# Two graph-attention layers: steps of the guard at slots relative to each unit, the scores turned a slot behind the maxima, no bias where the layer has none

### Which function is being tuned?

```python
def gat(x, adj, W, a_src, a_dst, b):          # per graph; b only in layer 0
    h = (x @ W) per head                      # [8, 1024, 64]
    s = h . a_src (+ b);  d = h . a_dst       # [8, 1024] each
    e = leaky_relu(s[:, :, None] + d[:, None, :], 0.2)
    att = softmax(where(adj > 0, e, -inf), axis=-1)
    out = att @ h                             # layer 0: relu of it
```

### Which lines change?

The guard's steps are no longer at the same slots in every unit. `ENDS` holds a first slot for the unit during which they run (40 in unit 0, 46 in units 1 and 2), and `STEPS` the distances from it. In unit 0 all steps thus come six slots earlier, except the turn of the scores (`TURN_S`), which goes from slot 46 to 41; in units 1 and 2 only that turn moves, from 46 to 47, the other steps stay. Unit 0's own guard, ahead of the slots, keeps its place. DVE takes the maxima of the target scores ahead of the bias, no longer adds the zero bias in layer 1, and PE's turn of layer 1's scores waits for their copies instead of for that addition.

```diff
-        score_b = sb("score_b", [P, 2, H], fp32)
+        score_b = sb("score_b", [P, 1, H], fp32)
...
-        GUARD_A, TURN_S, COPY_S, GUARD_T, GUARD_B, GUARD_TOP, GUARD_C, EXPS = 46, 46, 47, 48, 49, 50, 51, 53
-        FACTORS = 54
+        ENDS = [40, 46, 46]
+        GUARD_A, TURN_S, COPY_S, GUARD_T, GUARD_B, GUARD_TOP, GUARD_C, EXPS, FACTORS = range(9)
+        STEPS = [0, 1, 1, 2, 3, 4, 5, 7, 8]
+
+        def end_step(u, step, s):
+            return s == ENDS[u] + STEPS[step]
...
-                        if prep and s == GUARD_A:
+                        if prep and end_step(u, GUARD_A, s):
                             guard_a(u + 1)
...
-                bias = score_b[:, layer(u):layer(u) + 1, :].to_broadcast([P, T, H])
+                nc.vector.tensor_reduce(d_max[:, 0:H], d.rearrange("p t h -> p h t"), AX.X, ALU.max)\
+                  .then_inc(guard, 1)
+                if layer(u):
+                    return
+                bias = score_b[:, :, :].to_broadcast([P, T, H])
                 if u == 0:
                     nc.vector.tensor_tensor(s_parts[:, :, 0:H], s, bias, ALU.add)
                 nc.vector.tensor_tensor(s, s, bias, ALU.add).then_inc(sT_made, 1)
-                nc.vector.tensor_reduce(d_max[:, 0:H], d.rearrange("p t h -> p h t"), AX.X, ALU.max)\
-                  .then_inc(guard, 1)
...
-            nc.vector.memset(s_parts[:, :, :], 0.0)
-            nc.vector.memset(score_b[:, 1, :], 0.0).then_inc(consts, 1)
+            nc.vector.memset(s_parts[:, :, :], 0.0).then_inc(consts, 1)
...
             def turn_s(u):
 
-                pe.wait_ge(sT_made, u + 4 if u else 1)
+                if layer(u):
+                    pe.wait_ge(low_copied, T * (u + 1))
+                else:
+                    pe.wait_ge(sT_made, u + 4 if u else 1)
...
-                        if s == TURN_S:
+                        if end_step(u, TURN_S, s):
                             for c in misc_free:
                                 wait(pe, *c)
                             turn_s(u + 1)
-                        if s == GUARD_T:
+                        if end_step(u, GUARD_T, s):
                             pe.wait_ge(turned_copied, u + 2)
                             guard_turn(u + 1)
-                        if s == GUARD_TOP:
+                        if end_step(u, GUARD_TOP, s):
                             guard_spread(u + 1)
                             misc_free = [(guard, G_ARGS * (u + 1) + G_TOP)]
```

More of the change, by code:

```diff
@@ L665, in _ @@
                         s = T * h + it
-                        if prep and s == EXPS:
+                        if prep and end_step(u, EXPS, s):
                             exponentials(u + 1)
@@ L1041, in _ @@
                             read_squares(1, job(X_SUM, s))
-                        if prep and s == GUARD_A:
+                        if prep and end_step(u, GUARD_A, s):
                             guard_a(u + 1)
-                        if prep and s == GUARD_B:
+                        if prep and end_step(u, GUARD_B, s):
                             guard_b(u + 1)
-                        if prep and s == GUARD_TOP:
+                        if prep and end_step(u, GUARD_TOP, s):
                             guard_top(u + 1)
-                        if prep and s == GUARD_C:
+                        if prep and end_step(u, GUARD_C, s):
                             guard_c(u + 1)
-                        if prep and s == COPY_S:
+                        if prep and end_step(u, COPY_S, s):
                             copy_turned(u + 1)
-                        if prep and s == FACTORS:
+                        if prep and end_step(u, FACTORS, s):
                             scale_factors(u + 1)
```

### What does the profiler show before the change?

One profiled execution on the slowest core, in us unless ns is written; L12 is line 12 of the kernel. 1 busy time (PEld: TensorE's weight loads), 2 busy tenths in 40 slices (PEclk: granted clock), 3 DMA queues, 4 the chain that ended last, 5 costly groups with the idle time before them and its releaser, 6 DMA issues.

```text
span 504.9 us, 20257 instructions; the slowest of 8 cores (500.3 to 505.0 us)
## 1 busy us (share of the span) xinstructions
PE 441.4 (87%) x8955; PEld 411.6 (82%) x8956; DVE 403.1 (80%) x832; ACT 373.1 (74%) x500; POOL 179.5 (36%) x285
## 2 busy tenths in 40 slices
PE   2997689999997988899979999999979999878670
PEld 2876578999987987789969999999969999878670
DVE  0457647767798789687987998788979997999994
ACT  3236486767684897999957788999857888999504
POOL 0006313321332433444422545345313525555213
PEclk9989598999998899999999999999989999989895
DMA  7930996310202612011004111110012112420004
GB/s 223 317 140 33 301 329 221 76 69 30 84 4 46 254 61 71 3 43 46 3 1 133 45 45 44 44 45 3 3 33 102 45 44 89 126 86 3 3 3 166
DMA packets 16023, 43.14 MB, mean 85 GB/s; under 512 B 1856, under 2 KB 4544, under 8 KB 15680
## 3 DMA queue, kind: packets, MB, share of 16 engines
q1 hardware_dynamic: 15504, 41.78, 25.3%
q10 hardware_dynamic: 432, 0.07, 0.1%
HBM read 37.39 MB, written 4.46 MB: 83 GB/s over the span
## 4 chain that ended last, share of the span: by engine, by line
PE 50%; DVE 27%; issue 10%; ACT 7%; DMA 3%; POOL 2%; ACTq 0%; DVEq 0%; POOLq 0%
PE acc L1090 26%; PE wide L1126 9%; DVE neg L845 5%; PE wide L1113 4%; PE misc L1113 4%; DVE xs L932 3%; ACT neg L537 3%; DVE total L879 2%; DVE far L870 2%; ACT xT L537 2%; DMA att_blocks<-in_A 2%; PE acc L1126 2%; DVE o L905 1%; DVE pos L852 1%; DVE y_parts L858 1%
## 5 line engine op out<-in xcount | busy, mean ns | idle before, releaser
L537 ACT ACTIVATE neg<-rows,sd 128x1024 fp8e4<-128x1024 f32 x168 | 182.2, 1141 | 3.5 <-DMA rows<-s_home 3.5
L1090 PE MATMUL acc<-y_parts,pos 128*128 128x65 f16 x2816 | 124.1, 197 | 19.1 <-DVE y_parts L858 13.6
L1090 PEld LDWEIGHTS acc<-y_parts,pos 128*128 128x128 fp8e4 x2816 | 110.0, 100 | 26.2 <-issue 10.7
L1090 PE MATMUL acc<-y_parts,neg 128*128 128x65 f16 x2816 | 123.1, 197 | 0.0
L466 POOL TENSOR_TENSOR y<-h_ones,pvq 128x260 f32<-128x260 f32 x128 | 94.5, 763 | 73.5 <-DVE y_parts L858 55.6
L1090 PEld LDWEIGHTS acc<-y_parts,neg 128*128 128x128 fp8e4 x2816 | 105.8, 100 | 0.0
L474 POOL TENSOR_TENSOR y_parts<-y,y_parts 128x260 f16<-128x260 f32 x64 | 47.2, 757 | 141.9 <-ACT y_parts L545 141.8
L1090 PEld LDWEIGHTS acc<-y_parts,adj_rows 128*128 128x128 fp8e4 x1792 | 60.5, 98 | 3.3 <-DVE total L879 1.5
L1090 PE MATMUL acc<-y_parts,adj_rows 128*128 128x65 f16 x1792 | 61.5, 194 | 1.4 <-DVE y_parts L858 1.4
L537 ACT ACTIVATE adj_rows<-rows,sd 128x1024 fp8e4<-128x1024 f32 x56 | 60.9, 1141 | 0.0
L1126 PE MATMUL wide<-weight,xT 128*128 128x272 f32 x160 | 44.0, 421 | 3.2 <-issue 2.8
(11 more groups left out here) (140 smaller groups left out, 630.7 us busy)
## 6 DMA issues: line engine op xcount, KB each, us to landing
rows<-s_home SPq DMA_DIRECT2D x31, 512.0 KB, 4.6
adj_rows<-in_adjT SPq DMA_DIRECT2D x16, 512.0 KB, 9.3
xs<-in_x SPq DMA_DIRECT2D x8, 512.0 KB, 10.7
out_x<-xs SPq DMA_DIRECT2D x8, 512.0 KB, 2.9
weight<-in_W SPq DMA_DIRECT2D x4, 512.0 KB, 15.7
xT<-in_xT SPq DMA_DIRECT2D x4, 512.0 KB, 11.2
xs<-in_xT SPq DMA_DIRECT2D x4, 512.0 KB, 11.1
neg<-in_W0T SPq DMA_DIRECT2D x1, 1024.0 KB, 8.2
```

The source lines that it names most:

```text
L537: nc.scalar.activation(edge_bufs(G)[0][:, t, :], s_ps[:, :] if G == 0 else rows[G % ROW_BUFS][:, :], ACT.Sign, bias=sd[graph(u)][:, t, H + ...
L1090: last = nc.tensor.matmul(acc[bank % ACCS][:, at:at + KD], edge[:, t, cols], y_parts[G % 2][:, k, t, part], start=(t == 0 and part == 0), ...
```

### How long did it take before?

| what | value |
|---|---|
| time, median of 3 runs | 505.1 us (504.14 to 505.43) |
| the profiled execution's own time | 507.01 us |
| its span (the slowest core's trace) | 504.9 us on the page |
| PE, DVE, ACT, POOL busy | 441.4, 403.1, 373.1, 179.5 us |
| chain that ended last: PE, DVE, issue, ACT, DMA | 50%, 27%, 10%, 7%, 3% |
| from 150 to 160 us: PE busy, DVE busy, granted PE clock | 7.31, 8.85, 0.83 |
| from 260 to 270 us: PE busy, DVE busy, granted PE clock | 7.35, 6.64, 0.83 |
| from 370 to 380 us: PE busy, DVE busy, granted PE clock | 8.47, 6.22, 0.83 |

### What was predicted before the run?

PE, DVE and ACT were taken as nearly full mid-unit, each losing time to the guard's chain at its end. 505.1 us less 5 (units 1 and 2) and 3 (unit 0) gave 497 us, range 490.5 to 502.5, eight times in ten.

### Did it help?

The kernel now needs 1.7% less time.

The changed kernel takes 496.4 us (median of 4 runs, 496.27 to 496.84) against 505.3 us before (4 runs, 504.14 to 506.53): ratio 0.9828, 95% interval 0.981 to 0.9846, so 8.9 us by the medians (8.7 us by the ratio), 1.7% faster. Runs in which one die ran at a lower clock are left out of every comparison and median in this document.

The account below looks back on a forecast made before the run.

Parts of the forecast that it names:

- Units 1 and 2, 2.5 us each: Turn of scores in units 1 and 2: DVE's and ACT's idle time behind PE comes through, 5 us in all.
- PE would meet DVE again two slots on: Units 1 and 2, at the turn of the maxima: PE waits for DVE there, about 1 us.
- the missing additions count for nothing: Zero-bias additions dropped in layer 1: about 0.2 us each, counted as no gain.
- that sum: Whole kernel: 505.1 us less 5 for units 1 and 2 and 3 for unit 0, giving 497 us.
- Unit 0, 3 us: Unit 0's end: scores' row stored some 10 us earlier is there in time; 3 us gained, mostly PE's 2.7 us wait.
- moves rather than goes: Unit 0, slots 40 to 45: PE's wait of about 3 us shifts to slot 45's projection, behind DVE's copy.
- The rival of 6 us at these steps: Unit 0: PE stands at four guard steps, some 6 us against 3, clock falling; part of a 508 us case, no separate chance.

### Why was the prediction right, and where a step of it was not?

The prediction was 497 us, range 490.5 to 502.5; 496.4 us was measured. Main cause: PE stood 3.1 to 3.5 us in each of three units, at the turn of the next unit's scores, for DVE's addition placed in the same slot, and each stand was followed by a stretch at half clock. Moving that turn one slot on in the kernel before, and nothing else, made it 7.4 us faster by the ratio (0.9854, interval 0.9838 to 0.9871) of the 8.7 us of the whole change (0.9828); by the medians (505.2 to 498.3 us, and 505.3 to 496.4 us) it is 7.0 of 8.9 us.

Below, stage 0-1 is the time from slot 11 of unit 0 to slot 11 of unit 1, as the median of the eight cores of one execution, and so on for 1-2 and 2-3.

**Units 1 and 2, 2.5 us each.** The turn was to come when DVE was done, and the gain to be what DVE had idle behind PE there (1.37 and 1.28 us). Stages 1-2 and 2-3 became 2.3 and 2.7 us shorter, right in size. With the zero bias no longer added or waited for, the turn could even stay in the old slot (497.3 us): what had cost time was the wait for the addition. Also right: that PE would meet DVE again two slots on for about 1 us (1.3 us at the turn of the maxima in unit 1, 1.2 us in unit 2), and that the missing additions count for nothing (with the additions and PE's wait for them put back behind the later turn, 496.5 us).

**The clock was left out of that sum.** The half-clock stretches were in the trace before (after the stand, a granted clock of 0.64 over 4.8 us, 0.61 over 4.4 us and 0.67 over 5.1 us), and the idle time of DVE that the forecast used was partly their effect: of the 1.37 us that DVE stood for PE's attend, 0.68 us were left where the clock did not fall. That the size came out all the same is partly luck, since the working had no term for the clock. With the same waits kept but each stand filled with eight useless matmuls, the clock stayed at 1.00 right after them and the kernel took 3.0 us less by the time (4.7 us by the stages). So about 3 of the 7.4 us would be the clock's and the other 4.4 us the stands' own; this split is an estimate by subtraction, and no run shows the second part by itself. By the granted clock, (1 - 0.64) x 4.8 = 1.7 us of PE's clock were withheld, (1 - 0.61) x 4.4 = 1.7 us and (1 - 0.67) x 5.1 = 1.7 us, 5.1 us in all, of which 3.0 us came back in the time. After a stand of 3.5 us an attend (PE's 32 small matmuls of a slot) took 1.6 us from its start to the next instruction, and 1.0 us at full clock. In the Trainium skill, the page "TensorE: Matmul & The Clock Gate" says in Part 1, on the HAM clock gate, that an idle PE is gated down from 2.4 to 1.2 GHz and recovers under work. The traces agree for the stands: 0.3 to 1.0 us behind each of them the granted clock went to 0.50, the lower of these two levels. Idle time is not all of it here, as the clock also fell in unit 0 in the course of 32 matmuls of 16 columns, with PE at work all the while.

**Unit 0, 3 us. The size held, the reason only in part.** The step said that ACT's wait of 8.3 us for the row of unit 1's scores, passed on to DVE and then to PE (2.7 us), was the cost, and that the earlier slots would lift it by having the row there in time; PE's wait at the turn was counted as only moved. The change did lift ACT's wait, and stage 0-1 became 3.1 us shorter. But 1.5 us of that came with the turn one slot on and nothing else, and 1.9 us with the whole change but unit 0's guard put back to slot 46, while ACT still waited 9.1 and 9.0 us on the slowest core. The earlier slots add the other 1.3 to 1.7 us. That the two came to 3 us together is luck.

How much of ACT's wait counts can be read between the cores of the kernel with unit 0's guard put back. With 5.7 to 7.1 us of waiting, stage 0-1 took 111.9 to 112.1 us; with 8.0, 8.2 and 9.0 us it took 112.8, 113.0 and 114.3 us. The wait lay on the chain that ended last, and yet nothing of it shows between 5.7 and 7.1 us; what came on top went with a longer stage (the core with 9.0 us had one half-clock stretch more than most as well). The time is that of the slowest core, and this kernel took 499.3 us (497.5 to 500.1), 2.0 to 2.8 us more than the two kernels measured beside it that keep the earlier slots (497.3 and 496.5 us). Whether the 1.3 to 1.7 us that the earlier slots add on the median core are the row's, or come from shorter stands (0.8 us at the turn instead of 2.1 to 2.3 us, with no half-clock stretch right behind), stays open: every run that moved the slots changed both.

**PE's wait in unit 0 "moves rather than goes".** Forecast about 3 us, measured 2.3 us in four pieces (0.76, 0.48, 0.71, 0.37 us), one of them at the projection of slot 45 behind DVE's sum, as said, against 3.1 us in one piece before. The rival of 6 us at these steps did not come. No piece was as long as the old stand, and the clock stayed at 1.00 from 140 to 150 us.

**Not foreseen.** DVE now stands 2.7 us for POOL's bound in unit 0, since the factors moved six slots and the bound did not. And ACT waits 14.2 us for rows in units 1 and 2 on the slowest core, where it had waited 2.3 us on the core read before the change. The second is a loss that the change leaves behind. Over the eight cores of the one execution, a wait of 5.4 us goes with a stage 2-3 of 105.7 us and one of 7.1 us with 107.0 us, at a granted clock of 1.00 on all of them. In stage 1-2 the three cores with 4.7 to 5.5 us and no half-clock stretch took 109.9 us, the two with 7.3 us took 111.5 us, and the three that had a half-clock stretch besides took 111.5 us with 5.1 us of waiting, and 113.0 and 113.4 us with 7.1 and 7.5 us. So some 5.5 us of such a wait are slack, and the slowest core loses about 1.6 and 1.1 us beyond it (an estimate from these figures). It rests on differences between cores; no run took the wait away by itself. The prediction had no term for it.

### What carries over to other kernels?

Look for a step whose operand is made by another engine in the same slot: there the consumer pays the whole lag of the producer, here 3.1 to 3.5 us three times. A delay of one slot, with own work in it, took most of it away. Price a TensorE stand with the clock that follows it, from the granted clock of the few microseconds behind it, not with its idle time alone. Before a long wait on the critical chain is taken for a cost, ask how much of it is slack; take the wait away alone, or keep it and take the rest away, and see. Where the cores of one execution wait differently long, set the wait beside the length of the stage core by core: the wait up to which the length stays flat is the slack, and the rest is the cost on the slowest core.

### What did the runs show of the hardware?

Useless work made the kernel faster: eight float32 matmuls of 256 columns in the place of each stand took 3.7 us, kept the granted clock at 1.00 where it had been 0.83 over ten microseconds, and saved 3.0 us of 505.2. Four stands of 0.4 to 0.8 us within 7 us left the clock at 1.00; one of 2.3 us was followed by 0.83 over the next ten microseconds, and one of 3.1 us by 0.64 over 4.8. The clock also fell with no stand at all: in the changed kernel PE was busy without a gap from 150 to 170 us, began 32 float32 matmuls of 16 columns at 156.3 us, and from 158.8 to 165.4 us the granted clock was 0.50.
